# Router scores of the second expert layer from products of the attention's inputs and outputs

## Chip, cores, metric

One core of a Trainium2 chip runs the whole program. The metric is the device time of one execution in microseconds, lower is better. The kernel before takes 791.68 us, the median of three runs (791.17 to 791.79).

## What is computed

x has 8 sequences of 512 tokens, 128 channels, all float32:

```python
x = x + 0.5 * ffn(layernorm(x))      # first expert layer
x = x + attn(layernorm(x))           # gated linear attention, 16 heads of 8
x = x + 0.5 * ffn(layernorm(x))      # second expert layer, same weights
```

`ffn` is a mixture of 8 experts (128 to 512 to 128, gelu). The router gives `softmax(xf @ router_w)`, and each token goes to its two best experts, rank 0 and rank 1. An expert takes at most 512 tokens of a rank, the first in token order; what is over gets zero. A token's output is the sum of its two experts' outputs, each times its softmax share, plus a bias. `attn` projects x to q, k, v and gates, runs a recurrence over the 512 positions with a state of 8 by 8 in each head, gates the output, normalises it over the channels and multiplies by `Wo`.

A product with the router is linear. The sum's row is the input row plus s times the projected output row, where s is the output's scale; its mean-free product with the router is therefore the sum of two products. The layernorm's scale of the sum is positive, so it changes no choice of expert, only the softmax shares.

## The kernel before

**Layout.** The 4096 tokens are 32 tiles of 128, `g.x[:, t, :]`, one token on each partition. Tile t = 4b + q holds quarter q (positions 128q to 128q+127) of sequence b.

**First expert layer**, `ffn(..., "first")`. Its routing is like the second's, but by quarters of tiles in token order.

**Attention**, `attention_core`. The recurrence is cut into 8 blocks of 64 positions (`NBK`), each of 16 chunks of 4 (`NCH`). An order written out by hand, the loop over `i` from -2 to 7 and `c` from 0 to 15, puts in each chunk the recurrence of block i, the products of block i+1 and the projections of block i+2. In each chunk TensorE does the recurrence's matmul u (`add_YS`, L1239) and VectorE answers with three operations (L1698, L1700, L1682), on which the next u waits; what else stands in a chunk on TensorE comes after u in its queue and ahead of the next u. `collect` (L1247) gathers outputs; `kinv_pass` (L1175) has to wait for ScalarE's inverse norms. In block 6 and the first chunks of block 7, `project_out` (L1259) multiplies finished outputs by `W.out`, which holds the centred output weights in 128 columns and the identity in 128 more; VectorE measures the second half and ScalarE copies them over `xnT`, the normalised inputs (`keep_projection`, L1418). In block 7 `keep_clock` (L1272) issues a matmul that nobody reads in each chunk. GpSimd forms block-local products and adds the scaled outputs to x for quarters 0 to 2 (`add_attention`, L1608). SP's queue carries the spreading of X through HBM.

**Second expert layer**, `ffn(..., attended=True)`. Its head, in each engine's order:
- VectorE: scales of quarters 0 to 2 (`offsets_of_earlier`, L655); statistics of the last quarter's projected outputs, their scale, the sums into x and the sums' statistics (`attend_last`, L662); the last quarter's rows (`normalise_last`, L684); the choice of rank 0 for quarters 0 to 2, then for 3 (`choose_by_time`, L692); running sums (L717); positions and slots (`place_all`, L755, `slots`, L721); then all of it for rank 1 (`choose_second`, L736); one-hots of the slots; `add_bias`.
- ScalarE: rows of quarters 0 and 2 (`normalise`, L532), between them four of the eight copies of transposed rows (`columns`, L541), and the other four after.
- GpSimd: rows of quarter 1 (L330), then 64 indirect DMAs of a tile each into `dispatched_rows` (`dispatch`, L306), 32 for rank 0 and 32 for rank 1.
- TensorE: the last projection (`project_last`, L358), then in four rounds transposes of two times four tiles (L377) and their products with the router (`score`, L380, L384), with matmuls that nobody reads between; the place products of both ranks (`places_all`, L399); then 38 matmuls of 512 columns that nobody reads (L466), and the experts.

Then 16 expert runs of `up` (L440), gelu, `down` (L457); rows of run r are loaded by SP (L283), which waits before run 0 for rank 0's 32 dispatches and before run 8 for rank 1's. After each run GpSimd scatters its 4 tiles into `expert_outputs` (L319), in the same queue as the dispatches and after all of them. Before run 13's rows, SP waits for all of rank 0's scatters and loads them back; at the end it does so for rank 1, and the result is stored.

## Time and profile before

| what | value |
|---|---|
| median of 3 runs | 791.68 us |
| the profiled execution | 788.7 us, its span 786.9 us |
| TensorE busy | 619.8 us (79%), 2865 matmul records |
| VectorE busy | 464.1 us (59%) |
| ScalarE busy | 315.7 us (40%) |
| GpSimd busy | 547.1 us (70%) |
| mean granted TensorE clock | 0.908 of full speed |
| first layer, attention, second layer | to 197, to 564, to the end |

The span runs from the first to the last instruction, and the times of all rows count from its start. A float32 matmul shows as two records. "Idle before" is the time that the engine stood still ahead of an instruction, with what ended it. PEclk is the granted clock as a share of 2.4 GHz, 0.50 being 1.2 GHz.

### The profile page before, as it was taken

To read this page: it belongs to the slowest core of one execution; us is meant where nothing else is said; L and a number is where in the kernel's file an instruction comes from. 1 tells how busy PE (TensorE), PEld (TensorE's weight loads), DVE (VectorE), ACT (ScalarE), POOL (GpSimd) and SP (SyncE) were. 2 spreads that over 40 slices of the span, in tenths; PEclk is the share of its full clock that TensorE was granted. 3 is DMA by queue.
4 is the path that set the end of the run, shared out by engine and by line. 5 is a ranking of instruction groups with operands and counts; after the bars stand their busy time and mean duration, and the time that the engine had idled before them with its cause. 6 is when DMAs were issued, how large, how long until landed. Compare 5 with 4: busy or idle time off the path is not lost. (4 is left out here: it accounts for less than half of the span.)

```text
span 786.9 us, 9417 instructions
## 1 busy us (share of the span) xinstructions
PE 619.8 (79%) x2865; PEld 415.8 (53%) x2865; DVE 464.1 (59%) x1199; ACT 315.7 (40%) x626; POOL 547.1 (70%) x562
## 2 busy tenths in 40 slices
PE   6768999995666677877787877776776969999980
PEld 4635787774333444444454545554672438777760
DVE  6685212222774787888879888989879411221323
ACT  3513323361366746464646462431141022324532
POOL 1777777566069989899998989926316777776571
PEclk8569999998577999999999999999977989999995
DMA  9923545831404040504041322220211134547418
GB/s 313 404 98 119 171 133 160 240 98 42 107 1 120 7 114 0 121 7 115 10 112 30 90 61 61 67 55 0 65 44 41 50 115 133 167 130 223 147 42 223
DMA packets 79121, 83.37 MB, mean 106 GB/s; under 512 B 7540, under 2 KB 67619, under 8 KB 76000
## 3 DMA queue, kind: packets, MB, share of 16 engines
q1 hardware_dynamic: 70880, 66.49, 29.8%
q0 software_dynamic: 8192, 16.29, 6.1%
q8 instruction: 23, 0.38, 0.2%
q14 instruction: 26, 0.21, 0.1%
HBM read 53.90 MB, written 29.36 MB: 106 GB/s over the span
## 5 line engine op out<-in xcount | busy, mean ns | idle before, releaser
L1117 PE MATMUL att_ps_u<-att_Y_S,constants 128*128 128x256 f32 x256 | 90.0, 433 | 65.6 <-DVE att_Y_S L1682 65.1
L1117 PEld LDWEIGHTS att_ps_u<-att_Y_S,constants 128*128 128x128 f32 x256 | 39.4, 192 | 126.0 <-DVE att_Y_S L1682 123.4
L307 POOL DMA_INDIRECT dispatched_rows<-xnT,second_slot x64 | 62.7, 980 | 40.0 <-issue 40.0
L307 POOL DMA_INDIRECT dispatched_rows<-xnT,first_slot x64 | 62.4, 975 | 35.7 <-issue 19.2
L319 POOL DMA_INDIRECT expert_outputs<-second_y,second_put_rows x64 | 64.4, 1007 | 30.0 <-issue 17.4
L319 POOL DMA_INDIRECT expert_outputs<-first_y,first_put_rows x64 | 64.5, 1007 | 30.0 <-issue 17.4
L602 ACT ACTIVATE second_hT<-second_bank 128x512 f32<-128x512 f32 x64 | 38.2, 597 | 98.3 <-PE second_bank L440 98.3
L1698 DVE TENSOR_TENSOR att_Y_S<-att_ps_u,att_K_bar 128x256 f32<-128x256 f32 x128 | 54.1, 423 | 37.2 <-PE att_ps_u L1117 35.3
L1117 PE MATMUL att_ps_o<-att_Z_S,constants 128*128 128x256 f32 x256 | 73.1, 384 | 0.0
L602 ACT ACTIVATE first_hT<-first_bank 128x512 f32<-128x512 f32 x64 | 38.2, 597 | 74.3 <-PE first_bank L440 74.3
L1700 DVE TENSOR_REDUCE att_ps_states<-att_Y_S 128x64 f32<-128x320 f32 x128 | 63.4, 495 | 4.4
L1682 DVE TENSOR_TENSOR att_Y_S<-att_Y_and_decay,att_ps_states 128x320 f32<-128x320 f32 x128 | 62.3, 487 | 5.0
L457 PEld LDWEIGHTS second_bank<-second_w,second_hT 128*128 128x128 f32 x512 | 59.5, 192 | 7.2 <-issue 7.2
L457 PEld LDWEIGHTS first_bank<-first_w,first_hT 128*128 128x128 f32 x512 | 59.5, 192 | 7.2 <-issue 7.2
L457 PE MATMUL first_bank<-first_w,first_hT 128*128 128x128 f32 x512 | 59.6, 275 | 0.0
L457 PE MATMUL second_bank<-second_w,second_hT 128*128 128x128 f32 x512 | 59.6, 275 | 0.0
L440 PE MATMUL first_bank<-first_xT,first_w 128*128 128x512 f32 x128 | 59.0, 604 | 0.0
L440 PE MATMUL second_bank<-second_xT,second_w 128*128 128x512 f32 x128 | 58.6, 601 | 0.0
L833 DVE COPY second_y<-second_bank 128x512 f32<-128x512 f32 x14 | 9.7, 692 | 81.9 <-PE second_bank L457 81.9
L833 DVE COPY first_y<-first_bank 128x512 f32<-128x512 f32 x14 | 9.7, 692 | 81.4 <-PE first_bank L457 81.4
L1369 ACT ACTIVATE att_ps_u<-att_X_spread 128x512 f32<-128x512 f32 x64 | 39.0, 610 | 36.5 <-DVE att_Y_S L1698 35.7
L1117 PEld LDWEIGHTS att_ps_o<-att_Z_S,constants 128*128 128x128 f32 x256 | 49.2, 193 | 7.3 <-DVE att_Z_S L1692 0.2
(326 smaller groups left out, 1307.4 us busy)
## 6 DMA issues: line engine op xcount, KB each, us to landing
att_X_spread<-spread_columns SPq DMA_DIRECT2D x16, 1024.0 KB, 6.8
first_w<-in_L_ffn_w SPq DMA_DIRECT2D x32, 256.0 KB, 3.3
second_w<-in_L_ffn_w SPq DMA_DIRECT2D x32, 256.0 KB, 3.2
xnT<-expert_outputs SPq DMA_DIRECT2D x12, 512.0 KB, 6.9
dispatched_rows<-first_expert_rows SPq DMA_DIRECT2D x4, 1024.0 KB, 9.0
expert_outputs<-first_expert_rows SPq DMA_DIRECT2D x4, 1024.0 KB, 15.0
first_expert_rows<-dispatched_rows SPq DMA_DIRECT2D x16, 256.0 KB, 4.3
second_expert_rows<-dispatched_rows SPq DMA_DIRECT2D x16, 256.0 KB, 4.1
```

The source lines that it names most:

```text
L307: nc.gpsimd.indirect_dma_start(out=g.xe_dram, out_offset=bass.IndirectOffsetOnAxis(ap=R.slot[:, k, t:t + 1], axis=0), in_=xn[:, t, :], in_ ...
L319: nc.gpsimd.indirect_dma_start(out=g.y_dram, out_offset=bass.IndirectOffsetOnAxis(ap=put[:, n:n + 1], axis=0), in_=y[:, u, j, :], in_offse ...
L440: nc.tensor.matmul(ps_h[f][:, :], w1s[:, r % 4, f * P:(f + 1) * P], xT[:, u, :], start=True, stop=True).then_inc(up_done, 1)
L457: ins = nc.tensor.matmul(dst[:, j * P:(j + 1) * P], hT[:, u, f, j * P:(j + 1) * P], w2s[:, r % 4, f, :], start=(f == 0), stop=(f == NF - 1))
L602: nc.scalar.activation(hT[:, r % 2, f, :], ps_h[f][:, :], ACT.Gelu_apprx_tanh).then_inc(h_ready, 1)
L833: V.tensor_copy(y[:, r % NY, :, :], ps_y[r % 2][:, :].rearrange("p (j d) -> p j d", j=NJ)).then_inc(y_ready, 1)
L1117: return nc.tensor.matmul(out, w, x, start=start, stop=stop, skip_group_check=not (start and stop))
L1369: nc.scalar.activation(pc[m % 2][:, :, :, :], Xs[:, h, :, :, lo:lo + 2 * C], ACT.Copy).then_inc(x_in, 1)
L1682: V.tensor_tensor(Es[:, :, :, :], chunk(YF[:, i % 2], c, C + 1), states(n, C + 1), ALU.mult).then_inc(E_ready, 1)
L1698: V.tensor_tensor(Es[:, :, :, 0:C], u, chunk(Kbar[:, i % 2], c, C), ALU.mult).then_inc(R_ready, 1)
L1700: V.tensor_reduce(S[:, (n + 1) % SLOTS], Es[:, :, :, :], AX, ALU.add).then_inc(state, 1)
```

## The change

The raw scores of all 32 tiles are kept in a new buffer, `g.scores`. In attention blocks 5 and 6, TensorE multiplies the 32 tiles of normalised inputs by the router (`score_inputs`, 8 groups of four matmuls with 8 columns), and VectorE scales them back by their root into `g.scores` at the starts of blocks 6 and 7. TensorE also turns the centred output weights and multiplies them by the centred router, which gives `W.out_router`; ScalarE copies both. In block 7, chunks 5 to 10, six groups multiply the outputs of quarters 0 to 2 by it, in place of `keep_clock`, and VectorE adds them in chunks 12 and 13. The second layer adds the last quarter's (`score_last`, `complete_scores`), chooses and places rank 0, and only then sums and normalises the last quarter; the differences to the maximum are scaled after that. The transposes, their copies and the `score` calls of the second layer are gone, and so are the matmuls between them; four of 512 columns that nobody reads come instead. GpSimd dispatches by quarters, and the last quarter's rows are waited for ahead of its own. The core of the diff:

```diff
@@ second layer, gpsimd (line 335) @@
         pool.wait_ge(rows_ready, 2)
-        pool.wait_ge(rows_last[1], 1)
         pool.wait_ge(R.slots_known[0], 1)
-        for t in range(NTILE):
-            dispatch(0, t)
+        for q in range(4):
+            if q == 3:
+                pool.wait_ge(rows_last[1], 1)
+            for b in range(NB):
+                dispatch(0, 4 * b + q)
@@ second layer, tensor (lines 364 to 490) @@
+    def score_last():
+        for b in range(NB):
+            ins = nc.tensor.matmul(scores_last[:, b, :], g.oT[:, b, 3 * P:4 * P], g.W.out_router, start=True, stop=True)
+        ins.then_inc(scored, 1)
...
             project_last(m)
-        keep_clock(1, 256, bank[5])
-    for q in range(4):
+        score_last()
+        keep_clock(4, CAP, bank[0])
+    for q in range(0 if attended else 4):
         transposes(2 * q)
         transposes(2 * q + 1)
-        if attended and q < 3:
-            keep_clock(1, 256, bank[5])
         score(2 * q)
-        if attended and q < 3:
-            keep_clock(1, 128, bank[5])
         score(2 * q + 1)
@@ second layer, scalar (line 548) @@
         normalise(0)
         root_of_last(1, g.out_scale)
-        for n in range(4):
-            columns(n)
@@ second layer, vector (lines 670 to 720) @@
+    def complete_scores():
+        dve.wait_ge(scored, 1)
+        dve.wait_ge(g.scores_kept, 3)
+        own = g.scores[:, last, :]
+        route(V.tensor_tensor(R.raised[:, 0:NB, :], scores_last,
+                              g.out_scale[:, 6, last].rearrange("p (b o) -> p b o", o=1).broadcast_to([P, NB, E]), ALU.mult))
+        route(V.tensor_tensor(own, own, R.raised[:, 0:NB, :], ALU.add))
+    def choose_by_time():
         def spread(a):
-            return column(a).rearrange("p b (q o) -> p b q o", o=1).broadcast_to([P, NB, n, E])
-        ties = g.c("tieorder").rearrange("p (b q e) -> p b q e", b=1, q=1).broadcast_to([P, NB, n, E])
-        d, w = some(R.shifted[:, :, :]), some(R.work[:, :, :])
-        scores = some(logits_last if lo == 3 else logits)
-        dve.wait_ge(scored, 2 * hi)
-        route(V.tensor_reduce(column(R.rowmax[:, 0, :]), scores, AX, ALU.max))
-        V.tensor_tensor(d, scores, spread(R.rowmax[:, 0, :]), ALU.subtract).then_inc(R.shift_known, 1)
-        dve.wait_ge(R.shift_known, 1 if lo == 0 else 2)
-        route(V.tensor_scalar(w, d, 0.0, None, ALU.is_equal))
-        route(V.tensor_tensor(w, w, ties, ALU.mult))
-        route(V.tensor_reduce(column(R.order[:, 0, :]), w, AX, ALU.max))
-        dst = first_all.rearrange("p e (b q) -> p b q e", q=4)[:, :, lo:hi, :]
-        route(V.tensor_tensor(dst, w, spread(R.order[:, 0, :]), ALU.is_equal))
+            return a.rearrange("p (b q o) -> p b q o", q=4, o=1).broadcast_to([P, NB, 4, E])
+        scores = g.scores[:, :, :].rearrange("p (q b) e -> p b q e", q=4)
+        d, w = (a[:, :, :].rearrange("p (b q) e -> p b q e", q=4) for a in (R.shifted, R.work))
+        route(V.tensor_reduce(R.rowmax[:, 0, :].rearrange("p (b q) -> p b q", q=4), scores, AX, ALU.max))
+        route(V.tensor_tensor(d, scores, spread(R.rowmax[:, 0, :]), ALU.subtract))
+        route(V.scalar_tensor_tensor(R.work[:, :, :], R.shifted[:, :, :], 0.0, ramp(NTILE, "tieorder"), ALU.is_equal, ALU.mult))
+        route(V.tensor_reduce(R.order[:, 0, :], R.work[:, :, :], AX, ALU.max))
+        route(V.tensor_tensor(first_all.rearrange("p e t -> p t e"), R.work[:, :, :], wide(R.order[:, 0, :], NTILE), ALU.is_equal))
+    def scale_shifted():
+        d = R.shifted[:, :, :].rearrange("p (b q) e -> p b q e", q=4)
+        V.tensor_tensor(d, d, by_time_spread(g.x_scale[:, 6, :]), ALU.mult).then_inc(R.shift_known, 1)
+        dve.wait_ge(R.shift_known, 1)
...
     def add_bias(q):
+        if attended and q == 0:
+            dve.wait_ge(rows_ready, 2)
+            dve.wait_ge(rows_last[0], 1)
...
         offsets_of_earlier()
         attend_last()
-        normalise_last()
-        choose_by_time(0, 3)
-        choose_by_time(3, 4)
+        complete_scores()
+        choose_by_time()
         running_first()
         place_all(0)
+        sum_last()
+        normalise_last()
+        scale_shifted()
@@ attention, tensor (lines 1130 to 1334) @@
     def column_sums():
-        nc.tensor.matmul(pc[0][:, :, :, :].rearrange("p v b t -> p (v b t)")[:, 0:D], g.c("ones"), W.wo,
-                         start=True, stop=True).then_inc(g.columns_summed, 1)
...
+    def turn_output_weights():
+        pe.wait_ge(act2, act2_count(NBK - 2, "pb13"))
+        nc.tensor.transpose(p2[1][:, 256:256 + D], W.out[:, 0:D], g.c("ident")).then_inc(router_passed, 1)
+    def route_outputs():
+        pe.wait_ge(router_kept, 1)
+        mm(p2[1][:, 384:384 + E], W.out_turned, W.router_centred).then_inc(router_passed, 1)
+    def score_inputs(tiles):
+        pe.wait_ge(cols_ready, 8)
+        if tiles[0] == 2 * NB:
+            pe.wait_ge(act2, act2_count(NBK - 1, "pb13"))
+        for n in tiles:
+            lo = E * (n % (2 * NB))
+            ins = mm(p2[1][:, lo:lo + E], xnT[:, n % NB, P * (n // NB):P * (n // NB + 1)], g.router[:, :])
+        if tiles[-1] % (2 * NB) == 2 * NB - 1:
+            ins.then_inc(x_scored, 1)
+    def score_outputs(tiles):
+        pe.wait_ge(g.scores_kept, 2)
+        for n in tiles:
+            ins = mm(p2[1][:, E * n:E * (n + 1)], g.oT[:, n % NB, P * (n // NB):P * (n // NB + 1)], W.out_router)
+        if tiles[-1] == 3 * NB - 1:
+            ins.then_inc(o_scored, 1)
     def pa13_pass(j):
+        if j == NBK - 1:
+            pe.wait_ge(g.scores_kept, 1)
+            pe.wait_ge(router_kept, 2)
...
+            if i == NBK - 3:
+                if c == 8:
+                    turn_output_weights()
+                if c in (8, 11, 12, 14):
+                    lo = 4 * (8, 11, 12, 14).index(c)
+                    score_inputs(range(lo, lo + 4))
+                if c == 14:
+                    route_outputs()
+            if i == NBK - 2 and c in (9, 11, 13, 15):
+                lo = 2 * NB + 2 * (c - 9)
+                score_inputs(range(lo, lo + 4))
             if i == NBK - 1:
                 if c == 0:
                     pe.wait_ge(X_copied, NBK)
-                keep_clock(BT * 4 if fills_at(i, c) is None else BT)
+                if 5 <= c < 11:
+                    score_outputs(range(4 * (c - 5), 4 * (c - 4)))
+                else:
+                    keep_clock(BT * 4 if fills_at(i, c) is None else BT)
@@ attention, scalar (lines 1418, 1515) @@
     def keep_projection(n):
         q, m = n // 4, n % 4
+        act.wait_ge(x_scored, 1 if q < 2 else 2)
...
+            if i == NBK - 3 and c == 9:
+                act.wait_ge(router_passed, 1)
+                nc.scalar.activation(W.out_turned, p2[1][:, 256:256 + D], ACT.Copy).then_inc(router_kept, 1)
+            if i == NBK - 3 and c == 15:
+                act.wait_ge(router_passed, 2)
+                nc.scalar.activation(W.out_router, p2[1][:, 384:384 + E], ACT.Copy).then_inc(router_kept, 1)
@@ attention, vector (lines 1743 to 1840) @@
+    def keep_input_scores(m):
+        s = slice(2 * NB * m, 2 * NB * (m + 1))
+        dve.wait_ge(x_scored, m + 1)
+        dve.wait_ge(router_kept, 2)
+        V.scalar_tensor_tensor(g.scores[:, s, :], p2[1][:, 0:2 * NB * E].rearrange("p (n e) -> p n e", e=E), 0.5,
+                               stat_work[:, 4, s].rearrange("p (n o) -> p n o", o=1).broadcast_to([P, 2 * NB, E]),
+                               ALU.mult, ALU.mult).then_inc(g.scores_kept, 1)
+    def add_output_scores(part):
+        s = slice(0, 3 * NB)
+        own = flat(tmpx[:, :, :])[:, 0:3 * NB * E].rearrange("p (n e) -> p n e", e=E)
+        if part == 0:
+            dve.wait_ge(o_scored, 1)
+            dve.wait_ge(o_scaled, 2)
+            V.tensor_tensor(own, p2[1][:, 0:3 * NB * E].rearrange("p (n e) -> p n e", e=E),
+                            g.out_scale[:, 6, s].rearrange("p (n o) -> p n o", o=1).broadcast_to([P, 3 * NB, E]),
+                            ALU.mult).then_inc(o_weighted, 1)
+        else:
+            dve.wait_ge(o_weighted, 1)
+            dve.wait_ge(g.scores_kept, 2)
+            V.tensor_tensor(g.scores[:, s, :], g.scores[:, s, :], own, ALU.add).then_inc(g.scores_kept, 1)
...
+    V.scalar_tensor_tensor(W.router_centred, pc[0][:, :, :, :].rearrange("p v b t -> p (v b t)")[:, D:D + E], -1.0 / D,
+                           g.router[:, :], ALU.mult, ALU.add).then_inc(g.weights_made, 1)
...
+            if i >= NBK - 2 and c == 0:
+                keep_input_scores(i - (NBK - 2))
+            if i == NBK - 1 and c in (12, 13):
+                add_output_scores(c - 12)
@@ macaron_kernel (line 1933) @@
+W.out_turned, W.out_router = W.k, W.q[:, 0:E]
+W.router_centred = sb("router_centred", [P, E])[:, :]
+g.scores = sb("scores", [P, NTILE, E])
```

## Rows read from the trace of the kernel before

**Rows 1.** The chain of waits, merged, in order of time: start us, us, what
```profile
583.94 3.37 PE second_bank L384 x16
...
592.06 0.20 DVE second_slot L725
```

**Rows 2.** POOL in order of time: start us, us, operation, [idle before <-releaser]
```profile
593.41 1.20 POOL L307 DMA_INDIRECT dispatched_rows<-xnT,second_slot  x1 [20.84 <-issue]
...
675.65 0.97 POOL L319 DMA_INDIRECT expert_outputs<-second_y,second_put_rows  x1 [0.30 <-issue]
```

**Rows 3.** TensorE in order of time, the head and the expert stage of the second layer
```profile
564.74 3.69 PE L361 MATMUL second_bank<-weight_out,gated_outputs 128*128 128x256 f32 x16 [2.06 <-PEq L933]
...
571.06 1.06 PE L384 MATMUL second_bank<-router,second_cols 128*128 128x8 f32 x8
...
596.65 0.40 PE L403 MATMUL second_bank<-second_second_choice,tri_bf 128*128 128x256 bf16 x1 [6.15 <-DVE second_second_running L752]
...
624.48 7.46 PE L466 MATMUL second_bank<-constants 128*128 128x512 f32 x17
...
638.37 2.05 PE L427 MATMUL second_bank<-constants,second_expert_rows 128*128 128x128 f32 x8 [6.42 <-DMA second_expert_rows<-dispatched_rows]
...
645.21 3.60 PE L440 MATMUL second_bank<-second_xT,second_w 128*128 128x512 f32 x8
...
730.17 0.66 PE L427 MATMUL second_bank<-constants,second_expert_rows 128*128 128x128 f32 x4 [0.60 <-DMA second_expert_rows<-dispatched_rows]
```

**Rows 4.** VectorE in order of time, attention's last block and the second layer's head
```profile
548.85 0.68 DVE L1704 TENSOR_TENSOR gated_outputs<-att_ps_o,att_ZO 128x512 f32<-128x512 f32 x1
...
570.55 0.20 DVE L1874 RECIPROCAL output_scales<-output_scales 128x8 f32<-128x8 f32 x1 [0.28 <-ACT output_scales L530]
...
571.95 2.16 DVE L674 SCALAR_TENSOR_TENSOR x_tokens<-second_bank,output_scales,x_tokens 128x128 f32<-128x128 f32 x8
...
578.04 0.20 DVE L1874 RECIPROCAL sum_scales<-sum_scales 128x8 f32<-128x8 f32 x1 [1.21 <-ACT sum_scales L530]
...
579.13 2.14 DVE L688 TENSOR_SCALAR xnT<-x_tokens,sum_scales 128x128 f32<-128x128 f32 x8
...
587.67 0.23 DVE L709 TENSOR_TENSOR second_shifted<-second_bank,second_rowmax 128x64 f32<-128x64 f32 x1
...
589.15 0.69 DVE L718 TENSOR_TENSOR_SCAN second_first_running<-constants,second_first_choice 128x256 bf16<-128x256 f32 x1
...
592.17 0.58 DVE L741 SCALAR_TENSOR_TENSOR second_work<-second_first_choice,second_shifted 128x256 f32<-128x256 bf16 x1
...
592.78 0.42 DVE L747 TENSOR_REDUCE second_rowmax<-second_work 128x32 f32<-128x256 f32 x1
...
594.60 1.27 DVE L751 TENSOR_TENSOR second_second_choice<-second_work,second_order 128x256 bf16<-128x256 f32 x1
```

**Rows 5.** ScalarE in order of time, the head of the second layer
```profile
574.74 3.17 ACT L537 ACTIVATE xnT<-x_tokens,sum_scales 128x128 f32<-128x128 f32 x8
```

**Rows 6.** TensorE in order of time, attention's blocks 5, 6 and 7
```profile
465.25 1.22 PE L1117 MATMUL att_ps_u<-att_Y_S,constants 128*128 128x256 f32 x2 [1.23 <-DVE att_Y_S L1682]
...
468.50 0.59 PE L1117 MATMUL att_ps_u<-att_Y_S,constants 128*128 128x256 f32 x2
...
472.30 0.68 PE L1117 MATMUL att_ps_stage<-constants,att_inverse_norms 128*128 128x128 f32 x4 [0.51 <-ACT att_inverse_norms L1386]
...
477.56 0.70 PE L1117 MATMUL att_ps_u<-att_Y_S,constants 128*128 128x256 f32 x2 [0.33 <-DVE att_Y_S L1682]
...
479.83 0.70 PE L1117 MATMUL att_ps_u<-att_Y_S,constants 128*128 128x256 f32 x2 [0.70 <-DVE att_Y_S L1682]
...
515.03 0.70 PE L1117 MATMUL att_ps_u<-att_Y_S,constants 128*128 128x256 f32 x2 [0.28 <-DVE att_Y_S L1682]
...
534.50 0.70 PE L1117 MATMUL att_ps_u<-att_Y_S,constants 128*128 128x256 f32 x2 [0.70 <-DVE att_Y_S L1682]
```

**Rows 7.** Windows of 3 us: span, then each engine's busy us (count), PEclk, DMA
```profile
583.00:586.00 3.00, 2.75 (x18) 2.51 (x16) 2.48 (x6) 2.37 (x3) 0.00 (x0) 0.70 0.00 0
```

42 lines of the change are left out of this document (20 added, 22 removed).

## The prediction, made before the changed kernel had run

> **What bounds the kernel now.** I read four views, in this order. The chain of waits comes first: between the attention's last block and the first dispatch it is one line of small steps (normalise, transpose, copy, score, choose), and the 8-column score matmuls L384 stand in it, sixteen of them for 3.37 us at the end; the line closes with the slot numbers at 592.25 [rows 1]. Second, POOL: its first dispatch follows at 593.41 and from there its 64 dispatches run back to back until the first scatter at 675.65, 82.2 us or 1.28 us each [rows 2]. All later work hangs on this row of issues: rank 0's 32 scatters follow, then the load of expert 13's rows, for which TensorE waited only 0.60 us at 730.17 [rows 3]. So whatever moves the first dispatch moves the end, as long as TensorE's expert stage moves by nearly as much. Third and fourth, VectorE's and TensorE's order of time give the prices [rows 3, 4].
>
> **The head of the second layer.** Before, VectorE adds the last quarter's rows (571.95), measures and normalises them (to 579.13+2.14 = 581.27), and waits for TensorE and ScalarE; slots are known at 592.25. After, it goes at 571.95 straight to the scores:
> - complete_scores, two dependent operations over 64 elements at 0.23 plus 0.03 between dependent ones: 0.52.
> - choose_by_time over 256 elements: two reductions, a subtraction, one fused compare and multiply, each 0.42 by the 256-element reduction at 592.78, plus 0.04: 1.84. The fused one is not in the trace as float32 alone; with a bf16 input it took 0.58 (592.17). I take 0.42, nearest in types; bounds 0.42 to 0.58.
> - the one-hot with turned output: 1.27 by the row at 594.60, plus 0.03.
> - running sum, place matmuls, positions, slots: 589.15 to 592.25, unchanged, 3.10 [rows 1, 4].
>
> Together 6.76: slots at 578.71, **13.54 earlier**. What comes next latest? POOL's own quarter was done 20.84 before 593.41, at 572.6 [rows 2]; ScalarE's third quarter took 3.17 at 574.74 because columns came first [rows 5]; now it follows at about 570.5 and ends near 573.7, 5 us of slack. TensorE is free: its 16 records of projection start at 564.74 and take 3.69, the eight new 8-column matmuls 1.7 (a matmul is two records; sixteen records took 3.37 at the half clock, 0.21 each, so 0.105 at the full one and 0.84 for a group of four, where 1.06 at 571.06 includes the last one's way through the array), and keep_clock(4, 512) is 8 records at 7.46/17 = 0.44, 3.5: free at 573.6, where the place matmuls are wanted at 576.3 [rows 1, 3]. The last quarter's rows are now dispatched as numbers 25 to 32, 31 us after the first, and are normalised 10 us after it. Removed columns and transposes on ScalarE and TensorE cost nothing more and save only by this path.
>
> The second choice is moved behind sum_last and normalise_last: 4.88 (571.95 to where the wait of 1.21 before 578.04 began), the root 0.28, scales 1.09, normalise 2.14, scale_shifted 0.46, choose_second 4.48 (592.17 to the place matmul at 596.65): 13.33 after 578.71 is 592.04, only 4.6 earlier [rows 3, 4]. Its slots are wanted by POOL 42 us after the first dispatch, so that is hidden. But TensorE's 38 clock-keeping matmuls stand behind it: they ended at 631.94 and now end at 627.3, while expert 0's rows would be there at 638.37-13.54 = 624.8. TensorE is held 2.5 us. Against that, it comes into the expert stage without its pause of 6.42, hence at the full clock: the 6.84 from 638.37 to 645.21 held a half-rate stretch (8 transposes 2.05, where 4 take 0.43 later); at full rate transposes 0.43, copy 0.7, eight records 3.44, transposes 0.43 and latencies make 5.2. Its stage moves by 11.0+1.6 = 12.7; it needs 13.54-0.60 = 12.94. The end gains **13.3** [rows 3]. The keeping run itself started at half rate and may be 2 us longer or shorter: its bounds give 11.3 to 13.5.
>
> **The chain's last blocks.** A chunk takes 2.27 us (477.56 to 479.83), and TensorE's new groups must fit in its pause before the next u.
> - Block 5: chunk 8, a transpose and a group, about 1.0 into a pause of 1.23: hidden. Chunk 11 has no pause: the inverse norms' matmuls waited 0.51 for ScalarE and end where the next u starts; 0.84 in full, plus an estimated 0.2 for the 128-column copy that ScalarE now does ahead of them (its 128-column rows go at 3.17/8 = 0.4 each, the bound above): 1.0. Chunk 14: a group and one more matmul, 1.05, into 0.70: 0.35.
> - Block 6: in chunks 9, 11 and 15 the trace has pauses as long as a group; chunk 13 has 0.28 before the u at 515.03: 0.55.
> - Block 7: six groups take the place of keep_clock(256), half of 0.44 twice over, 0.44; 0.4 more into pauses of 0.70, as before 534.50: hidden [rows 3, 6].
> Sum **1.9**; bounds 0 and 8x0.84+6x0.4 = 9.1 (nothing hidden).
> VectorE: keep_input_scores twice at chunk 0, whose pauses hold it. add_output_scores at chunks 12 and 13 is 192 elements, between 0.23 for 64 and 0.42 for 256, some 0.35 each, of which 0.05 overlaps the operation before; in chunk 12 add_O (0.68) already fills the pause, in chunk 13 two statistics do: **0.6**, bounds 0 and 1.3 (all four operations in full) [rows 4]. column_sums, the centred router and the one further count for open_banks lie where VectorE waits for the load of the first layer's last rows: 0. SP's and GpSimd's queues get nothing new in the attention, since the products stay in SBUF.
>
> **The clock.** In block 5 the clock fell to 1.2 GHz after two chunks of only a u and a collect: the u took 1.22, and the next one came 3.25 later instead of 2.27, +0.98 [rows 6]. In block 7, chunks 5 to 10, keep_clock goes and groups of 8 columns come. Do these hold the clock? From 583 to 586 TensorE counted 2.75 of 3.00 us as busy, nearly all of it such matmuls, and the mean clock was 0.70, so it fell from 2.4 to 1.2 GHz in it [rows 7]. So I do not count on them, and put in one such fall, **0.9**; bounds 0 and three falls, 3.0; below nothing, if the new matmuls in chunk 8 of block 5 keep the old fall away, -1.0. The Trainium skill, "TensorE: Matmul & The Clock Gate", Part 1, has the clock set by how busy TensorE has been lately; taken by the busy share, the groups would keep it high and the sum would be 0.9 better. The row speaks against that reading.
>
> Sum: -13.3+1.9+0.6+0.9 = **-9.9**. The profiled execution took 788.7 (span 786.9) and would take 778.8; the median of the runs lies 3.0 above it, and I take the difference over: 791.68-9.9 = 781.8.
>
> **Rivals.**
> 1. The second choice gets the bound. VectorE's eight normalise operations (0.27 each, 2.14 at 579.13) now run beside POOL's dispatches, which they did not before. If each blocks the other in turn, up to 2.2 comes on either POOL's row or the second choice, and by it on the 38 keeping matmuls. For: the 64 dispatches took 82.2, where 64 of 0.97+0.30 make 81.3, so something slowed a few. Against: 0.9 is all they lost, beside some 20 us of VectorE's work [rows 2, 4]. With two more clock falls the gain is 9.9-2.2-2.0 = 5.7: 786.0. The Trainium skill, "SBUF — State Buffer", Who interferes with whom, says that a float32 tensor_scalar from SBUF to SBUF can take the port pair it shares with GpSimd, which then cannot write descriptors; by it this rival's 2.2 would be due in full, without the clock.
> 2. The chain hides nothing: 9.1 and 1.3 in place of 1.9 and 0.6, a gain of 13.3-9.1-1.3-0.9 = 2.0: 789.7. Against: the pauses of 0.70 to 1.23 stand in the rows [rows 6].
> 3. Slower: without keep_clock and with 8-column work the clock stays at 1.2 GHz through blocks 5 to 7. Each chunk costs 0.98; with 2.5 for the chain's other costs it decides from (13.3-2.5)/0.98 = 11 chunks on. Sixteen chunks, a block, give 15.7-10.8 = +4.9: 796.6. Against: one chunk at half rate was enough to bring the clock back at 468.50 [rows 6].
> 4. The head's path is not what sets the first dispatch, and it hardly moves: some other condition of POOL is as late. The latest that the rows show is ScalarE's quarter, 573.7 [rows 5]. Its price is the whole 13.3 with the chain's 3.4 kept, at most +3.4: 795.1; with a few us of it left, no change.
>
> **Chances and range.** Forecast (a gain of 8.5 to 13.4) 0.74; rival 1 (5.7 to 8.5) 0.14; rival 2 0.06; more gain than 13.4 0.01; rival 4 0.02; rival 3 0.03. This kernel's measurement can tell about 0.2%, 1.6 us. Faster: 0.74+0.14+0.06+0.01 = 0.95; same 0.02; slower 0.03. The range takes in the best bounds (no fall, the old one gone, some hidden: -13.2) and rival 1: 778.5 to 786.0.
>
> **What would show it.** Right: slots near 578.7 plus the chain's delay of about 3, first dispatch 1.1 later, 64 dispatches still 82 us; u intervals long in chunks 11 and 14 of block 5 and 13 of block 6; TensorE goes from the keeping matmuls into expert 0 with a pause near 0, and waits under 1 us for expert 13's rows. Wrong: dispatches above 1.3 us beside normalise; several u of 1.2 us in block 7; a long wait of TensorE or none at all before expert 13; a first dispatch less than 8 us earlier.

## The result, and the profile after

The changed kernel takes 786.2 us in the median of eight runs (782.68 to 787.4); the kernel before, on the same chip, 791.42 (788.66 to 794.79). The ratio is 0.9921, 95% interval 0.9901 to 0.9941: faster by 6.3 us, if the ratio is taken on the 791.68 that the forecast started from, where 9.9 was forecast. The profiled execution took 782.68, its span 780.9, at a mean granted clock of 0.898. The page of the changed kernel, busy time by engine:

```profile
PE 625.3 (80%) x2884; PEld 423.3 (54%) x2884; DVE 463.9 (59%) x1200; ACT 311.6 (40%) x620; POOL 547.1 (70%) x562
```

Busy time says nothing here: VectorE and GpSimd have as much as before, TensorE 5.5 us more, and the kernel is faster. The head of the second layer shows where the gain is. TensorE, the changed kernel, in order of time:

```profile
572.23 3.69 PE L363 MATMUL second_bank<-weight_out,gated_outputs 128*128 128x256 f32 x16 [2.06 <-PEq L940]
575.76 1.85 PE L369 MATMUL second_bank<-weight_q,gated_outputs 128*128 128x8 f32 x16
577.46 3.68 PE L467 MATMUL second_bank<-constants 128*128 128x512 f32 x8
...
624.79 10.03 PE L467 MATMUL second_bank<-constants 128*128 128x512 f32 x23
634.66 1.04 PE L428 MATMUL second_bank<-constants,second_expert_rows 128*128 128x128 f32 x8
...
724.23 0.60 PE L428 MATMUL second_bank<-constants,second_expert_rows 128*128 128x128 f32 x4
```

VectorE, the changed kernel: the choice, the slots, the last quarter's rows, the second choice:

```profile
579.44 0.22 DVE L697 TENSOR_TENSOR second_exponentials<-second_bank,output_scales 128x64 f32<-128x64 f32 x1
...
581.78 1.27 DVE L711 TENSOR_TENSOR second_first_choice<-second_work,second_order 128x256 bf16<-128x256 f32 x1
...
585.88 0.19 DVE L727 SCALAR_TENSOR_TENSOR second_slot<-second_slot_base,second_over_capacity 128x32 uint32<-128x32 f32 x1
...
592.23 2.27 DVE L684 TENSOR_SCALAR xnT<-x_tokens,sum_scales 128x128 f32<-128x128 f32 x8
...
597.19 1.27 DVE L753 TENSOR_TENSOR second_second_choice<-second_work,second_order 128x256 bf16<-128x256 f32 x1
```

GpSimd, the changed kernel: its first dispatch and its first scatter:

```profile
586.95 1.09 POOL L307 DMA_INDIRECT dispatched_rows<-xnT,second_slot  x1 [6.88 <-DVE second_slot L727]
...
669.32 0.97 POOL L319 DMA_INDIRECT expert_outputs<-second_y,second_put_rows  x1 [0.30 <-issue]
```

**To read off.** From the start of the last projection to the first dispatch it was 593.41-564.74 = 28.67 us [rows 2, 3]; now it is 586.95-572.23 = 14.72, 13.95 less. The 64 dispatches take 82.37, as before (82.24). What released GpSimd is now named, VectorE's slots. TensorE goes from its unread matmuls straight into expert 0, with no idle time before 634.66, and has none before expert 13's rows at 724.23 either, where it had waited 0.60 [rows 3].

**Where the rest of the gain went.** The last projection starts at 572.23 instead of 564.74, 7.5 us later. I took the starts of VectorE's state product (one per chunk, 128 in all) out of each trace; the intervals between them give the time of a block. Chunk c's interval runs from its own product to that of chunk c+1, so a group that TensorE does in chunk c, behind u of c, delays the next u and shows in interval c+1. "Chunk 8 took 2.75" below means such an interval. This table is worked out in that way; block 7 has 15 intervals, and what follows the last of them is left out:

```
                       block 5 starts   block 5   block 6   block 7
before                     443.99        37.66     37.47     36.23
changed                    447.95        37.17     37.83     39.90
difference                  +3.96        -0.49     +0.36     +3.67
```

Nothing was edited in the chunks of blocks 0 to 4. The chunks 8 to 11 of block 7 took 2.75, 3.34, 3.48 and 3.35 us, where they had taken 2.34, 2.27, 2.36 and 2.27, which makes 3.68; what the other chunks of the block gained and lost cancels out. TensorE there, the changed kernel, in order of time (L1129 is the helper that issues every matmul of the attention; `att_ps_stage<-weight_q,gated_outputs` is a group of the new output scores, 8 records; the turned router lies in the buffer of `weight_q`):

```profile
535.68 0.70 PE L1129 MATMUL att_ps_u<-att_Y_S,constants 128*128 128x256 f32 x2 [0.31 <-DVE att_Y_S L1748]
536.22 0.59 PE L1129 MATMUL att_ps_o<-att_Z_S,constants 128*128 128x256 f32 x2
536.65 0.95 PE L1129 MATMUL att_ps_stage<-weight_q,gated_outputs 128*128 128x8 f32 x8
...
546.20 1.20 PE L1129 MATMUL att_ps_u<-att_Y_S,constants 128*128 128x256 f32 x2
547.19 1.06 PE L1129 MATMUL att_ps_o<-att_Z_S,constants 128*128 128x256 f32 x2
548.04 1.72 PE L1129 MATMUL att_ps_stage<-weight_q,gated_outputs 128*128 128x8 f32 x8
549.61 1.20 PE L1129 MATMUL att_ps_u<-att_Y_S,constants 128*128 128x256 f32 x2
...
558.75 0.70 PE L1129 MATMUL att_ps_u<-att_Y_S,constants 128*128 128x256 f32 x2 [1.41 <-DVE att_Y_S L1748]
```

At 2.4 GHz (the first three rows) a chunk's three parts, u, o and the group, leave TensorE 0.31 us free; at 1.2 GHz they take 549.61-546.20 = 3.4 us with no idle time, and the chunk is bound by TensorE. The windows say the same (span, then PE, PEld, DVE, ACT, POOL busy us with counts, granted clock, DMA). The kernel before:

```profile
540.00:545.00 5.00, 3.52 (x15) 2.46 (x14) 4.46 (x16) 0.81 (x2) 0.00 (x0) 1.00 0.00 0
545.00:550.00 5.00, 3.29 (x13) 1.92 (x11) 4.69 (x14) 0.60 (x1) 2.85 (x2) 1.00 0.00 0
```

The changed kernel:

```profile
535.00:540.00 5.00, 4.21 (x27) 3.65 (x26) 4.34 (x13) 0.99 (x2) 4.92 (x3) 1.00 0.00 0
...
545.00:550.00 5.00, 5.00 (x20) 4.64 (x20) 3.53 (x14) 0.81 (x2) 0.00 (x0) 0.50 0.00 0
550.00:555.00 5.00, 5.00 (x17) 4.28 (x17) 2.73 (x8) 0.28 (x1) 1.88 (x1) 0.50 0.00 0
```

TensorE counted as busier ahead of the fall (4.21 of 5.00) than before at the full clock (3.52 and 3.29), and the clock fell all the same. The Trainium skill, "TensorE: Matmul & The Clock Gate", Part 1, has the clock set by how busy TensorE has been lately. If busy is what the profile counts, these rows speak against it, as the prediction's own row did [rows 7].

### The profile page after: what moved, and what is told of

It reads as the page before. It is cut to its first block and busy times, and to the rows that moved or that the text cites. A ratio compares the mean times of both kernels' runs of the same rounds, so it can differ in the third digit from the quotient of the medians.

```text
span 780.9 us, 9455 instructions
## 1 busy us (share of the span) xinstructions
PE 625.3 (80%) x2884; PEld 423.3 (54%) x2884; DVE 463.9 (59%) x1200; ACT 311.6 (40%) x620; POOL 547.1 (70%) x562
## 5 line engine op out<-in xcount | busy, mean ns | idle before, releaser
L1129 PE MATMUL att_ps_u<-att_Y_S,constants 128*128 128x256 f32 x256 | 94.0, 450 | 53.0 <-DVE att_Y_S L1748 52.4
L1129 PEld LDWEIGHTS att_ps_u<-att_Y_S,constants 128*128 128x128 f32 x256 | 41.4, 201 | 109.7 <-DVE att_Y_S L1748 106.7
L1129 PE MATMUL att_ps_o<-att_Z_S,constants 128*128 128x256 f32 x256 | 75.6, 395 | 0.0
L1129 PEld LDWEIGHTS att_ps_o<-att_Z_S,constants 128*128 128x128 f32 x256 | 50.7, 198 | 7.9 <-DVE att_Z_S L1758 0.2
```

The costliest lines, as they stand in the source:

```text
L1129: return nc.tensor.matmul(out, w, x, start=start, stop=stop, skip_group_check=not (start and stop))
```

## The experiments

Theory: the gain that is missing is the clock's fall in block 7, because the unread matmul of 256 columns (`keep_clock`) went. Rivals: VectorE's or TensorE's added work itself, a fall that comes by chance in any kernel, TensorE held behind its unread matmuls, GpSimd beside VectorE. The kernels stood in three groups, each on one chip with the kernel before beside it (its medians: 794.44, 792.39 and 792.8), and a ratio is always against that.

**1. The unread matmul back, beside the score groups.** Block 7, chunks 5 to 10:

```diff
                         if 5 <= c < 11:
                             score_outputs(range(4 * (c - 5), 4 * (c - 4)))
-                        else:
-                            keep_clock(BT * 4 if fills_at(i, c) is None else BT)
+                        keep_clock(BT * 4 if fills_at(i, c) is None else BT)
```

> The changed kernel, with keep_clock(256) issued again in chunks 5 to 10 of block 7, behind each group of scores. Theory (the clock fell because keep_clock went): in the changed kernel chunks 9 to 12 of block 7 take 3.34, 3.48, 3.35 and 2.96 us at 1.2 GHz; with the matmul back no u of 1.2 us is left there, these chunks take 2.3 to 2.75 as before the change, the block is 3 to 3.7 us shorter, and the kernel takes 782 to 783.5 where the changed one takes 786.2. Rival (the groups take TensorE's time in the chunk, the clock only follows): TensorE's work in the chunk rises from 1.8 to 2.25 of 2.27 us, so the long chunks stay or grow, and the kernel takes 786 to 788.

Measured: 782.02 us (779.21 to 782.76), ratio 0.9833 (0.9801 to 0.9866), which lies clear below the changed kernel's 0.9921. Chunks 8 to 11 of block 7 are at 2.34, 2.27, 2.35 and 2.27 again, with more work in them than in either kernel. TensorE, this kernel, order of time:

```profile
549.50 0.68 PE L1129 MATMUL att_ps_u<-att_Y_S,constants 128*128 128x256 f32 x2
550.01 0.59 PE L1129 MATMUL att_ps_o<-att_Z_S,constants 128*128 128x256 f32 x2
550.45 0.95 PE L1129 MATMUL att_ps_stage<-weight_q,gated_outputs 128*128 128x8 f32 x8
551.25 0.68 PE L1129 MATMUL att_ps_stage<-constants 128*128 128x256 f32 x2
551.83 0.70 PE L1129 MATMUL att_ps_u<-att_Y_S,constants 128*128 128x256 f32 x2
```

At the full clock the group and the unread matmul fit together between one u and the next, with next to no idle time. But chunk 13 took 3.04 where the changed kernel had 2.37. VectorE, this kernel; the two operations over 192 elements are `add_output_scores`, first the weighting by the output's scale, then the sum:

```profile
554.89 0.35 DVE L1823 TENSOR_TENSOR att_solve_term_x<-att_ps_stage,output_scales 128x192 f32<-128x192 f32 x1
...
557.25 1.02 DVE L1829 TENSOR_TENSOR scores<-scores,att_solve_term_x 128x192 f32<-128x192 f32 x1
```

GpSimd, the same kernel:

```profile
554.48 2.36 POOL L1681 TENSOR_TENSOR x_tokens<-x_tokens,xnT 128x1024 f32<-128x1024 f32 x1
556.79 1.28 POOL L1671 TENSOR_TENSOR gated_outputs<-gated_outputs,att_out_gate 128x512 f32<-128x512 f32 x1
```

VectorE's sum took 1.02. It began while GpSimd's product (556.79 to 558.07) was running and ended at 558.27, 0.2 us after it. In the changed kernel it came when the product was over, and took 0.35. GpSimd and VectorE, the changed kernel:

```profile
557.40 1.27 POOL L1672 TENSOR_TENSOR gated_outputs<-gated_outputs,att_out_gate 128x512 f32<-128x512 f32 x1
558.95 0.35 DVE L1830 TENSOR_TENSOR scores<-scores,att_solve_term_x 128x192 f32<-128x192 f32 x1
```

The 0.67 between the two times is the 0.67 by which chunk 13 is longer. The Trainium skill, "SBUF — State Buffer", Who interferes with whom, says that a VectorE instruction with two inputs in SBUF contends with a GpSimd instruction that reads SBUF, and that one with at most one such input, outside the modes that use two ports, does not. Both rows agree: the first operation reads one input from PSUM and took 0.35 beside GpSimd's sum at 554.48, the second reads two from SBUF.

**2. The kernel before, without the unread matmul** in the same six chunks:

```diff
-                        keep_clock(BT * 4 if fills_at(i, c) is None else BT)
+                        if not 5 <= c < 11:
+                            keep_clock(BT * 4 if fills_at(i, c) is None else BT)
```

> The kernel before, with keep_clock taken out of chunks 5 to 10 of block 7 and nothing put in its place. Clock theory: the clock falls to 1.2 GHz there once or twice; each chunk at half rate is about 0.5 longer (u 1.2 in place of 0.7), so 1 to 2 us slower than before, less than in the changed kernel, since no groups of 0.84 (1.7 at half rate) fill the slow chunks. Rival (the groups' own time is the cost): the clock stays and the time is that of before within 0.5.

Measured: 797.03 us (794.9 to 801.95), ratio 1.0034 (1.001 to 1.0058): slower by 2.7 us, where 1 to 2 were expected; the interval allows 0.8 to 4.6. TensorE, this kernel:

```profile
545.03 1.22 PE L1117 MATMUL att_ps_u<-att_Y_S,constants 128*128 128x256 f32 x2 [0.78 <-DVE att_Y_S L1683]
546.05 1.06 PE L1117 MATMUL att_ps_o<-att_Z_S,constants 128*128 128x256 f32 x2
547.82 1.22 PE L1117 MATMUL att_ps_u<-att_Y_S,constants 128*128 128x256 f32 x2 [0.72 <-DVE att_Y_S L1683]
```

The clock falls without any score group, in chunks 7 to 12. But each such chunk takes 2.79 to 2.86, 0.5 more than before (chunk 12, which VectorE fills, 0.1 more), and the block takes 38.92, 2.7 more. So the matmul that was taken away held the clock, and the groups in its place did not. The runs without a trace agree: the mean granted clock was 0.900 in the median of the 17 runs of the kernel before beside it and 0.8905 in that of the 12 runs of this kernel. The groups also raise the price of a chunk at half clock from 0.5 to about 1.1, since TensorE, idle for 0.72 to 0.78 us a chunk in these rows, is idle no more with them.

**3. Thirty-five unread matmuls of 512 columns instead of 38** ahead of expert 0, the changed kernel otherwise.

> The changed kernel with 35 in place of 38 unread matmuls ahead of expert 0. In the changed kernel they end at 634.8 and the rows of expert 0 should be there near 632.2. Theory (TensorE, held 2.6 us there, is the bound up to expert 13, by about 0.6 over POOL's row of scatters): TensorE starts 2.6 earlier, waits about 2 us for the rows of expert 13, and the end gains 0.3 to 0.6. Rival (TensorE is the only bound after the head): all 2.6 are gained.

Measured: 784.83 us (783.34 to 787.24), ratio 0.9883 (0.985 to 0.9915). TensorE, this kernel:

```profile
633.23 0.66 PE L428 MATMUL second_bank<-constants,second_expert_rows 128*128 128x128 f32 x4 [1.05 <-DMA second_expert_rows<-dispatched_rows]
...
724.69 0.66 PE L428 MATMUL second_bank<-constants,second_expert_rows 128*128 128x128 f32 x4 [1.66 <-DMA second_expert_rows<-dispatched_rows]
```

Expert 0's transposes start 633.23-587.75 = 45.48 us after this kernel's first dispatch, 2.2 sooner than in the changed kernel (634.66-586.95 = 47.71). TensorE gives 1.66 of that back in its wait for expert 13's rows, whose transposes start 136.94 after the first dispatch instead of 137.28: there the row of GpSimd decides, and at most 0.34 of the 2.2 is gained. Even the 0.34 is not clear of chance. The time from the first dispatch to expert 13's transposes, where TensorE waited for the rows, was 136.76 and 137.81 in the two profiles of the kernel before, and 137.39 in the second profile of the changed kernel (run in experiment 5), which had all 38 matmuls and waited all the same. TensorE, that profile:

```profile
724.82 0.66 PE L428 MATMUL second_bank<-constants,second_expert_rows 128*128 128x128 f32 x4 [0.82 <-DMA second_expert_rows<-dispatched_rows]
```

In experiment 3's profile block 7 was at half clock for longer, 42.07 in 15 intervals instead of 39.90, and the time of the runs cannot tell what three matmuls fewer do.

**4. Without the products of the inputs** in blocks 5 and 6: of each half's 16 matmuls the last alone is made, so the scores lack nearly all of the inputs' part. The rest is experiment 1.

```diff
-                for n in tiles:
+                for n in (tiles[-1:] if tiles[-1] % (2 * NB) == 2 * NB - 1 else ()):
```

> e1_keep_beside_scores without the input products in blocks 5 and 6 but for one matmul at the end of each half, so most input scores are left out of the choice of experts. Theory (these groups fit in TensorE's pauses but for chunks 12, 15 of block 5 and 14 of block 6): blocks 5 and 6 are 0.5 to 1.0 us shorter than in e1, by the chunks 12, 15 and 14. As forecast first (nothing hidden in chunks 11, 14 and 13): 1.9 shorter. The clock may fall at chunk 9 of block 5 as in the kernel before, which costs 0.9 and is to be told from the groups by the u of 1.2 us.

Measured: 780.67 us (779.49 to 783.37), ratio 0.9835 (0.9793 to 0.9877), which does not tell it from experiment 1. The intervals are compared with the changed kernel's, because the clock fell in block 5 of experiment 1's profile (38.29 instead of 37.17). Chunks 12 and 15 of block 5 take 2.32 and 2.37 where the changed kernel has 2.58 and 2.51, and chunk 14 of block 6 2.26 where it has 2.62. So the groups cost 0.26+0.14+0.36 = 0.76 us in the two blocks, and by the second profile of the kernel before (experiment 11) it is the same: 37.17-36.77 and 37.83-37.47, 0.76 together. In this kernel itself block 6 is only 0.18 shorter than in the changed one (37.65), since its chunk 10 took 2.44 where all others have 2.26 or 2.27; why was not looked into.

**5. The changed kernel again**, on the next chip.

> The changed kernel itself, unedited, as the yardstick for the others of this group on one chip; its first ratio was 0.9921. Theory (the missing 3.7 us of the gain are half-rate chunks in block 7): the fall of the clock in chunks 8 to 12 of block 7 is there again, the block's 15 intervals sum to 39 to 40 us, ratio 0.990 to 0.994. Rival (the fall in block 7 was a chance of one execution, like those of blocks 0 to 4): block 7 sums to about 36.5 and the ratio moves to 0.987.

Measured: 785.33 us (782.65 to 788.93), ratio 0.9907 (0.9872 to 0.9942). Block 7 took 39.98, with the same chunks long, as expected. Its last projection ran at half clock at first, which was not expected. TensorE, this run:

```profile
571.10 5.38 PE L363 MATMUL second_bank<-weight_out,gated_outputs 128*128 128x256 f32 x16 [2.06 <-PEq L940]
```

**6. The clock held, and the second sum moved** from chunk 13 to the end of the loop over the blocks, where GpSimd has nothing to do:

```diff
-                    if i == NBK - 1 and c in (12, 13):
-                        add_output_scores(c - 12)
+                    if i == NBK - 1 and c == 12:
+                        add_output_scores(0)
...
+            add_output_scores(1)
             measure_sums(1, range(4, NB))
             measure_sums(2, range(NB))
```

> The unread matmul stands beside the score group in chunks 5 to 10 of block 7, and the sum over 192 elements (scores plus weighted outputs) moves from chunk 13 to the end of the loop over the blocks. With the matmul kept, that sum took 1.02 us where it took 0.35 before, and GpSimd's product of gated outputs (1.28 us from 556.79) ran beside it. Theory (the sum waited for GpSimd's product, and chunk 13 was 3.04 instead of 2.27 for it): chunk 13 back at 2.27 to 2.37, block 7 at 36.1 to 36.3, time 0.7 us less than with the matmul alone, ratio about 0.982. Rival (chunk 13 is long for another cause, such as the clock): chunk 13 stays near 3.0 and the time does not move.

Measured: 778.51 us (775.82 to 781.77), ratio 0.9812 (0.9777 to 0.9846), 6.8 us below the changed kernel on the same chip. Chunk 13 is at 2.27 and block 7 at 36.11, even below the 36.23 of the kernel before. Block 7 of this profile and of experiment 5's differs by 39.98-36.11 = 3.9 and the spans by 781.6-777.2 = 4.4, so the traces show only a part of the 6.8. The windows of this kernel:

```profile
545.00:550.00 5.00, 5.00 (x30) 4.20 (x30) 4.69 (x18) 0.81 (x2) 0.00 (x0) 1.00 0.00 0
550.00:555.00 5.00, 2.46 (x11) 1.51 (x9) 4.69 (x14) 0.60 (x1) 4.55 (x3) 1.00 0.00 0
```

TensorE is counted as full from 545 to 550, with half as many matmul records again as the changed kernel there (30 for 20), and the clock stays at 1.00. So three counts stand side by side: 3.29 to 3.52 and 5.00 of 5.00 us kept the clock, 4.21 lost it. That chunk 13 went back when the sum left it shows that the sum made it long; that it was GpSimd's product it waited for rests on the times and on the section of the Trainium skill named in experiment 1, since the product itself was not taken away.

**7. The last quarter's rows first.** The changed kernel, but GpSimd waits for them ahead of its first dispatch, as before:

```diff
+                pool.wait_ge(rows_last[1], 1)
                 for q in range(4):
-                    if q == 3:
-                        pool.wait_ge(rows_last[1], 1)
```

> The changed kernel, but GpSimd waits for the last quarter's rows ahead of its first dispatch. Theory (the first dispatch sets the end one for one, once TensorE's slack of about 0.4 us is used): the rows are ready at 594.5 against slots at 586.1, so the first dispatch and the end come 8.0 to 8.4 us later: 794 us, ratio about 1.002, and TensorE pauses some 5.8 us before expert 0. Rival (TensorE's own row sets the end, since it has no pause before expert 13): it loses only what the pause before expert 0 costs beyond its matmuls' hold of 2.6 us, and the time rises by 5.8 us at most, 792 us or less.

Measured: 792.43 us (790.09 to 797.12), ratio 1.0 (0.9979 to 1.0021), 7.1 us more than the changed kernel beside it. GpSimd, this kernel:

```profile
596.41 1.09 POOL L307 DMA_INDIRECT dispatched_rows<-xnT,second_slot  x1 [14.99 <-issue]
```

TensorE, this kernel:

```profile
641.23 1.97 PE L427 MATMUL second_bank<-constants,second_expert_rows 128*128 128x128 f32 x8 [6.28 <-DMA second_expert_rows<-dispatched_rows]
...
733.50 0.66 PE L427 MATMUL second_bank<-constants,second_expert_rows 128*128 128x128 f32 x4 [1.23 <-DMA second_expert_rows<-dispatched_rows]
```

Its last projection starts at 573.46, so the first dispatch is 22.95 after it, 8.23 more than the 14.72 of the changed kernel. From there to the end of the span it is 790.3-573.46 = 216.84 against 780.9-572.23 = 208.67, 8.17 more. The first dispatch sets the end nearly one for one, as expected; by the medians the loss is 7.1, less than the 8.0 to 8.4 expected. Of the head's 13.95, 8.23 hang on the last quarter's rows being off the path to the first dispatch: the slots come ahead of them, and GpSimd waits for them only before its fourth quarter. With that wait back in front, and with the clock falling as it does (block 7 42.04 in this profile), the kernel is no faster than before. The rival, that TensorE's own row sets the end, does not hold here: TensorE waits for rows at both places.

**8. One score group of block 6 moved** from chunk 13 to chunk 12, on top of experiment 6.

> As the kernel with the unread matmul kept and the late sum, and in block 6 the score group of chunk 13 goes to chunk 12, where TensorE stood still for 0.75 us. Theory (in chunk 13 group and output gate's projection, 0.81 and 0.94, do not fit before the next u, and cost 0.35): chunk 14's interval falls from 2.61 to 2.27, chunk 13's rises by at most 0.1; 0.25 us in all, ratio 0.0003 lower, which the timing can hardly tell. Rival (VectorE's interval was long for its own work): the sum of the two intervals stays at 4.88.

Measured: 778.04 us (775.1 to 780.6), ratio 0.9807 (0.9774 to 0.9839). Chunk 14's interval is 2.27 instead of 2.62 and chunk 13's unchanged at 2.26: 0.35 us, more than the 0.25 that was expected, and the 0.1 that chunk 13 might have lost did not come. The timing cannot tell it from experiment 6. In this profile the clock fell in block 5 (38.63 instead of 37.17), whose chunks are the same in both kernels.

**9. Three unread matmuls into the pause before the last projection**, on top of experiment 6:

```diff
             for v in range(HD):
                 collect(NBK - 1, 1, v)
+            for _ in range(3):
+                keep_clock(BT * 4)
```

> The kernel with the held clock and the late sum, and three more unread matmuls of 256 columns after the attention's last collect, into TensorE's pause of 2.06 us before the last projection. In two of the profiles of the changed kernel and its variants (the second one of the changed kernel, and the one with the matmul beside the score groups) the clock fell in this pause: the projection took 5.38 us instead of 3.69, and the first dispatch came 16.0 to 16.3 us after the projection's start instead of 14.6 to 14.7. Theory (the fall comes of the pause, in some executions): with the matmuls in it the projection takes 3.69 always, the first dispatch comes 14.6 after its start, and the median falls by 0 to 0.8 us against the same kernel without them. Rival (the fall is set by what went before, or the matmuls hold up the projection): the projection is at 5.38 in this profile too, or starts more than 0.1 us later after the last collect, and the time is the same or up to 0.5 us longer.

Measured: 778.81 us (776.36 to 783.22), ratio 0.9831 (0.9799 to 0.9863); experiment 6 on the same chip 778.82. TensorE, this kernel:

```profile
565.96 1.46 PE L1129 MATMUL att_ps_stage<-constants 128*128 128x256 f32 x6
568.19 3.69 PE L363 MATMUL second_bank<-weight_out,gated_outputs 128*128 128x256 f32 x16 [0.77 <-PEq L940]
```

They fit into the pause and hold up nothing: the projection starts 2.06 us after the attention's last matmul of `att_ps_o`, as in experiment 6. But the projection also takes 3.69 without them, in all three profiles with the clock held and the sum moved (experiments 6, 8 and 10), so nothing was there to gain, and whether they would have caught the fall of experiment 5 stays open.

**10. Experiment 6 again.**

> The kernel with the held clock and the late sum once more, as the yardstick on this chip. Theory (it keeps all of what the changed kernel lost in block 7): block 7 at 36.1 to 36.3, ratio 0.978 to 0.985. Rival (its first ratio was lucky in the falls of blocks 0 to 4): ratio above 0.985.

Measured: 778.82 us (777.7 to 784.85), ratio 0.9842 (0.9809 to 0.9875), and block 7 took 36.13, both as expected.

**11. The kernel before again**, for a second profile. (The expectation counts seven other profiles; there were nine, with block 5's start in the same bounds.)

> The kernel before, unedited, for a second profile. Its first one began block 5 at 443.99, and all seven other profiles, of which one is of the kernel before with matmuls left out in block 7 alone, began it at 446.7 to 448.8. Theory (the first profile was a lucky execution in blocks 0 to 4, and its 3.0 us below the median are the same 3 us): block 5 begins at 446 to 448.5 here and the span is 789 to 791. Rival (the change itself costs 3 us in blocks 0 to 4): block 5 begins at about 444 again.

Measured: one time, 792.44 us, span 790.6. Block 5 starts at 447.54, with no clock fall in block 5 (36.77), and blocks 6 and 7 are as they were (37.47 and 36.22). TensorE, this run:

```profile
567.38 3.69 PE L361 MATMUL second_bank<-weight_out,gated_outputs 128*128 128x256 f32 x16 [2.06 <-PEq L933]
...
733.86 0.65 PE L427 MATMUL second_bank<-constants,second_expert_rows 128*128 128x128 f32 x4 [1.33 <-DMA second_expert_rows<-dispatched_rows]
```

GpSimd, this run:

```profile
596.05 1.22 POOL L307 DMA_INDIRECT dispatched_rows<-xnT,second_slot  x1 [20.82 <-issue]
```

Of 13 profiles only the first one of the kernel before starts block 5 ahead of 446.6. Its 3.6 us there against this one, of the same kernel, are the chance of one execution, and about the 3.0 by which it lay below the median. The granted clock differs with it: from 264 to 267 us it was 1.00 in the first profile and 0.50 in this one.

Block 7 by what its chunks 5 to 10 hold, over all profiles (15 intervals, us):

```
unread matmul alone                      36.23  36.22
score groups alone                       39.90  39.98  42.07  42.04
both, second sum in chunk 13             36.91  36.89
both, second sum after the loop          36.11  36.11  36.11  36.13
neither                                  38.92
```

## Why the prediction was right, and where it was not

The direction was right, and the gain too large: 781.8 us was forecast and 786.2 measured. The range, 778.5 to 786.0, is missed by 0.2 us by the plain median and holds the 785.4 that the ratio gives on the 791.68 it was made against.

**The head: right.** Forecast slots 13.54 earlier and 0.26 lost at TensorE, 13.3; measured 13.68 from the last projection's start to the slots (27.52 before, 585.88+0.19-572.23 = 13.84 after), 13.95 to the first dispatch, and 0.34 lost. The choice cost what its rows said, the fused compare and multiply 0.43 against 0.42. Whether those 0.34 are a loss at all is open, as experiment 3 says. TensorE was held as forecast: no pause before expert 0, and the stage at the full clock. The second choice came 597.19-572.23 = 24.96 after the projection's start, where it had been 594.60-564.74 = 29.86: 4.9 sooner [rows 3, 4], with 4.6 forecast. Rival 4, another condition of GpSimd that is as late, falls with the first dispatch, which moved by the whole 13.95; experiment 7 shows that it carries on to the end.

**Rival 1: no.** The eight normalise operations took 2.27 beside the dispatches, against 2.14 [rows 4], and the 64 dispatches 82.37 against 82.24 and, in the kernel before's second profile, 82.42. The prediction had read the Trainium skill, "SBUF — State Buffer", Who interferes with whom, as making 2.2 us due there. The section says that such an operation can take the ports that it shares with GpSimd, and gives no time; no stall near 2.2 shows, and whether the operations took the ports no run tells. VectorE and GpSimd did get in each other's way in this study, but in the attention and on another kind of operation, and only once the clock was held.

**TensorE in the chain: too dear.** 1.9 was forecast for blocks 5 and 6 (1.0, 0.35, 0.55); the runs show 0.26, 0.14 and 0.36, 0.76 in all. The term that was most wrong is chunk 11 of block 5, which I took as having no pause, with the full group and ScalarE's copy on top; 0.26 of 1.0 came. **VectorE: roughly.** 0.6 forecast; 0.26 in chunk 12 and 0.11 in chunk 13, and chunk 0 of block 7 gave 0.37 back, from 2.71 to 2.34 in all kernels with the new scores. Why it did was not looked into. (The 0.67 of chunk 13 came only with the clock held.)

**The clock: the step that failed.** "I do not count on them, and put in one such fall, 0.9; bounds 0 and three falls, 3.0." The mechanism was right: with the groups in the unread matmul's place the clock fell, in four profiles of four, and with both it did not, in six of six. The size was wrong twice. I took one fall of the length seen in block 5 of the kernel before; in block 7 the clock was at half for five to eight chunks. And I took its price from there, where TensorE had idle time: that fall cost 0.52 and 0.35 in two intervals (2.79 and 2.62), 0.87 together, which the prediction read as 0.98 for one chunk, from one u to the next, and with which rival 3 then counted every chunk. A chunk at half clock with idle time costs 0.5, by that fall and by experiment 2; a chunk with a score group costs 1.1, since its matmuls alone take 3.4 us at 1.2 GHz. Together the falls cost 39.90-36.13 = 3.8 to 42.07-36.13 = 5.9 us, where the upper bound was 3.0. The prediction held both halves of it: the groups' 1.7 us at half rate stand in [rows 1], and it wrote "hidden" for block 7, which is so at the full clock alone.

**The profile against the median.** By the profiles the span went from 786.9 to 780.9, 6.0 less. The last projection came 7.5 later where the terms for the chain and the clock made 3.4; of the 7.5, 3.96 lie in blocks 0 to 4, where nothing was edited, and are the luck of the first profile of the kernel before. Without them 10.0 were gained, near the 9.9 of the forecast, and that is luck too: too little for the clock was made good by too much for TensorE, by chunk 0 of block 7 and by a fall of block 5 that did not come again. Against the second profile of the kernel before it is 790.6 to 780.9, 9.7.

Yet the ratios of the two groups of runs give 6.3 and 7.4, the medians 5.2 and 7.1. The forecast had "the median of the runs lies 3.0 above it, and I take the difference over". Those 3.0 were one execution's luck, and the changed kernel's profiles did not have it, but its medians lie 3.5 and 1.9 above its two profiles all the same, for another reason: something in its usual execution is slower than in those profiled. Longer falls in block 7, such as the 2.1 more in the profiles of experiments 3 and 7, would account for most of it. The unprofiled runs have no trace, so this is not shown; but their mean granted clock is on record, and it fits. In the result's eight runs it was 0.888 to 0.895 in the six that took more than 785 us, and 0.898 and 0.899 in the other two.

With the clock held and the sum moved, the change gives 13.9 and 14.0 us by the medians (ratios 0.9812 and 0.9842), about what the head gains. That version beats both kernels.

## What to carry to other kernels

A matmul that nobody reads may be work all the same: before putting useful small matmuls in its place, look whether the granted clock stays up in the traces of both, and if there is room keep it beside them. Price a fall of the clock by what TensorE has in the stretch at half rate, where work that is hidden at 2.4 GHz can become the bound, and set the bounds by several chunks, not by one. And take a second profile before carrying the distance between profile and median over to the changed kernel.

## What was not expected of the hardware

- TensorE counted 4.21 of 5.00 us as busy with groups of 8-column matmuls and lost its clock, and counted 3.29 to 3.52 of 5.00 with 256-column ones and kept it. Nor was it idle for long ahead of the fall: the longest pause between 535 and 543 us, before the u at 540.61, was 0.74 us.
- VectorE's sum of 192 elements with both inputs in SBUF took 1.02 us instead of 0.35 beside a GpSimd product, while the one with an input in PSUM took 0.35 beside GpSimd's sum. Eight normalise operations beside indirect DMA issues lost 0.13 in all.
- An unchanged stretch of the program, blocks 0 to 4, began its next block anywhere from 443.99 to 448.80 over 13 profiles, by clock falls that come in some executions and not in others, as far as the two profiles of the kernel before were compared; in two profiles of 13 one of them came at the last projection or just before it and moved the first dispatch by 1.3 and 1.6 us.
